# The bf16 copy of the second norm: from a ScalarE cast to a VectorE normalization of its own

**Profile.** The page is one execution under the profiler, slowest core; times in us unless marked ns, Lnnn a source line. Parts: engine busy times, 40 slices in busy tenths (PEclk is TensorE's granted clock), DMA queues, the critical chain, the costliest instruction groups (busy, mean ns, idle before and its releaser), DMA issues.

```text
span 1539.3 us, 21213 instructions; the slowest of 8 cores (1527.8 to 1539.3 us)
## 1 busy us (share of the span) xinstructions
PE 1351.5 (88%) x7883; PEld 652.0 (42%) x7883; DVE 554.8 (36%) x887; ACT 365.0 (24%) x654; POOL 225.5 (15%) x193
## 2 busy tenths in 40 slices
PE   2267895688887999999999999999999999999993
PEld 1134473244444444444444444444444444444441
DVE  5647704687553100014123023123032132032187
ACT  4547523455555311110100100100100100100132
POOL 1022402043322300000000000000000000000067
PEclk9999977698786999999999999999999999999997
DMA  9978305821200894750840930921912913801167
GB/s 236 268 199 252 114 2 144 137 110 68 98 29 29 141 166 64 123 96 1 136 84 1 155 64 7 169 44 25 167 28 40 156 24 57 149 14 28 26 218 234
DMA packets 45522, 157.89 MB, mean 103 GB/s; under 512 B 5360, under 2 KB 16240, under 8 KB 38000
## 3 DMA queue, kind: packets, MB, share of 16 engines
q0 software_dynamic: 31696, 86.72, 35.3%
q1 hardware_dynamic: 13728, 69.83, 13.4%
HBM read 226.48 MB, written 16.78 MB: 158 GB/s over the span
## 4 chain that ended last, share of the span: by engine, by line
PE 76%; DMA 10%; issue 5%; DVE 4%; ACT 4%; POOL 0%; DVEq 0%; POOLq 0%; ACTq 0%; SPq 0%
PE PSA L842 27%; PE PSA L827 25%; PE PSA L569 5%; PE PSA L593 5%; PE PSA L525 4%; DMA arena<-wu 4%; DMA arena<-xb 3%; DMA arena<-we 2%; DMA arena<-wq 2%; PE PSA L518 1%; PE PSA L650 1%; PE PSA L558 1%; PE PSA L745 1%; PE PSA L747 1%; PE PSA L586 1%
## 5 line engine op out<-in xcount | busy, mean ns | idle before, releaser
L842 PE MATMUL PSA<-arena 128*128 128x512 bf16 x2048 | 445.0, 379 | 6.1 <-DVE arena L1024 4.8
L827 PE MATMUL PSA<-arena 128*128 128x512 bf16 x2048 | 443.9, 379 | 2.2 <-ACT arena L1109 1.1
L842 PEld LDWEIGHTS PSA<-arena 128*128 128x128 bf16 x2048 | 200.1, 98 | 249.7 <-issue 10.9
L827 PEld LDWEIGHTS PSA<-arena 128*128 128x128 bf16 x2048 | 200.1, 98 | 244.8 <-issue 4.4
L1035 DVE TENSOR_TENSOR arena<-PSA,arena 128x512 f32<-128x512 f32 x256 | 176.7, 690 | 231.4 <-PE PSA L842 231.3
L1248 ACT ACTIVATE arena<-PSA 128x1024 bf16<-128x1024 f32 x64 | 65.5, 1024 | 771.8 <-PE PSA L827 771.8
L1024 DVE TENSOR_TENSOR arena<-arena 128x1024 bf16<-128x1024 bf16 x64 | 44.3, 692 | 501.2 <-ACT arena L1248 501.2
L593 PE MATMUL PSA<-arena 128*128 128x512 bf16 x384 | 104.2, 400 | 17.8 <-DMA arena<-wq 14.7
L569 PE MATMUL PSA<-arena 128*128 128x512 bf16 x512 | 111.6, 380 | 1.6 <-DMA arena<-we 1.6
L494 POOL DMA_DIRECT2D arena<-wu x59 | 31.3, 530 | 431.5 <-PE PSA L827 431.5
L855 DVE BATCH_NORM_STATS2 stat<-arena 128x6 f32<-128x512 f32 x128 | 78.9, 679 | 28.7 <-DMA arena<-xb 28.7
(11 more groups left out here) (129 smaller groups left out, 984.3 us busy)
## 6 DMA issues: line engine op xcount, KB each, us to landing
arena<-xb SPq DMA_DIRECT2D x40, 1024.0 KB, 11.4
arena<-wu POOLq DMA_DIRECT2D x64, 512.0 KB, 13.9
arena<-wd POOLq DMA_DIRECT2D x8, 4096.0 KB, 30.6
arena<-we POOLq DMA_DIRECT2D x4, 2048.0 KB, 25.7
x1sp<-arena SPq DMA_DIRECT2D x8, 1024.0 KB, 3.9
arena<-x1sp SPq DMA_DIRECT2D x8, 1024.0 KB, 7.8
out<-arena SPq DMA_DIRECT2D x14, 512.0 KB, 3.8
arena<-wq POOLq DMA_DIRECT2D x8, 512.0 KB, 15.2
```

The costliest lines, as they stand in the source:

```text
L827: op = e.matmul(pv(512 * pb, 512), wub[m % NWU][:, k, :], xn2Tv[:, k, 512 * seg:512 * (seg + 1)], start=(k == 0), stop=(k == KD - 1))
L842: op = e.matmul(pv(512 * (4 + c), 512), hv[:, k, 128 * tt:128 * (tt + 1)], wdb[g % 2][:, k, 512 * c:512 * (c + 1)], start=(k == 0), stop=( ...
```

**Old kernel.**

| what | value |
|---|---|
| time, median of 3 runs | 1543.24 us (1541.71 to 1767.36) |
| profiled execution: its own time / its span | 1541.2 us / 1539.3 us (slowest of cores at 1527.8 to 1539.3) |
| busy share: PE, DVE, ACT, POOL | 88%, 36%, 24%, 15% |
| chain that ended last, by engine | PE 76%, DMA 10%, issue 5%, DVE 4%, ACT 4% |
| the 35 steps | about 292 to 495 us of the span |

**Computes.**

```python
x = x + attn(_layernorm(x), ...)          # 16 heads; 48 pooled remote keys and 1024 local ones
h = _layernorm(x)                         # the second norm
logits = h @ gate_w                       # 8 columns, top 2; their sum scales the expert product
y = square(relu(h @ up_w)) @ down_w + (h @ expert_weight) * top2(logits).sum(-1, keepdims=True)
x = x + _layernorm(y) * ln_gamma + ln_beta
```

**Change tried.** VectorE applies the normalization a second time, with a bf16 output, straight from the residual: `rounded` moves from ScalarE's program (a copy of `xn2f`, step 4tt+5) to VectorE's (step 4tt+4, where the float32 norm stood). The float32 norm `second_norm`, from which GpSimd takes its two adds, goes one step back, to 4tt+5. The waits of the copy go with it. GpSimd no longer waits for the bf16 copy, since the float32 norm comes after it on the same engine. For the last tile both stand one behind the other on VectorE.

```diff
@@ gpsimd_program
                 e.tensor_tensor(out=xqt[tt % 3], in0=xqt[tt % 3], in1=betv, op=ALU.add).then_inc(s_x1b)
-                e.wait_ge(s_xn2b, tt + 1)
                 if tt >= 1:
                     e.wait_ge(s_gtr, 8 * tt)
                 e.tensor_tensor(out=xn2lob, in0=xn2f, in1=xn2b, op=ALU.subtract).then_inc(s_lo)
@@ vector_program
-            def second_norm(tt):
+            def rounded(tt):
+
+                n = NT + tt
                 if tt >= 1:
                     e.wait_ge(s_lo, tt)
+                    e.wait_ge(s_gtr, 8 * (tt - 1) + 4)
+                e.wait_ge(s_rstd, n + 1)
+                e.tensor_scalar(out=xn2b, in0=xqt[tt % 3], scalar1=col(mv_c(n)), scalar2=col(rs_c(n)),
+                                op0=ALU.subtract, op1=ALU.mult).then_inc(s_xn2b)
+
+            def second_norm(tt):
                 normalize(NT + tt, xn2f, xqt[tt % 3])
...
                 tt, seg = side(a, 4)
                 if seg == 0:
+                    rounded(tt)
+                if seg == 1:
                     second_norm(tt)
...
+            rounded(7)
             second_norm(7)
@@ scalar_program
-            def rounded(tt):
-
-                e.wait_ge(s_xd, XD + tt + 1)
-                if tt >= 1:
-                    e.wait_ge(s_gtr, 8 * (tt - 1) + 4)
-                    e.wait_ge(s_lo, tt)
-                e.copy(out=xn2b, in_=xn2f).then_inc(s_xn2b)
...
-                tt, seg = side(a, 5)
-                if seg == 0:
-                    rounded(tt)
...
-                if tt == 0:
-                    rounded(7)
```

**After the run.** Change in run time: -1.1%.

The changed kernel takes 1525.85 us (median of four runs; 1524.78 to 1525.96) against 1543.9 us (median of four; 1541.71 to 1767.36). One run of the kernel before, at 1767.36 us, was in a slow state and is left out from here on, which leaves 1543.24 us as its median. The ratio is 0.9887, with a 95% interval of 0.9875 to 0.9899: 1.13% or 17.4 us faster. The profiled execution spans 1523.2 us on its slowest core, where the kernel before spanned 1539.3 us.

A forecast was written before the change was run, and what follows sets the result against it. In the 35 steps no engine is full; late ScalarE or VectorE operations idle TensorE. Saving 12 to 13 us, less 2 us lateness, plus 5 us clock, was put at 16 us (1.0%): 1527 us, range 1516 to 1540.

The forecast's parts named there:

- The direct part: In the steps that held ScalarE's cast: 7 tiles at about 1.8 us saved, 12 to 13 us, less 2 us.
- VectorE's lateness: In the 35 steps: 2 us taken off the saving because VectorE would be late.
- VectorE's price: Bf16 normalization added on VectorE: 1.35 us each like the float32 one, eight of them 10.8 us more.
- where it has room: Steps taking VectorE's added norm: 9.96 us busy in 12.00 us, the norm already in one of two steps.
- The clock: TensorE's stretch at 0.64 behind the cast's gap: 2 us back in each of three widest tiles, 5 us in all.
- The gate's half-rate stretch: Behind the cast's gap: part of the 0.64 clock is the gate's doing and stays; no separate size given.
- The sum: Whole kernel: saving at the cast, less VectorE's lateness, plus clock, together 16 us or 1.0%.
- The later stages: Stages after the 35 steps: TensorE's own, starting earlier by the same amount as was won.
- The rival: VectorE's small scaling waits for both GpSimd passes: 4 us per tile, 28 us lost, 1555 us; chance of slower 0.03.

**Why the prediction was right.**

The cause of the measured 17.4 us is ScalarE's cast of 1.88 us, which stood in program order ahead of evictions for which TensorE waits. That has been shown by putting ScalarE's time back and nothing else: two idle copies of 1.03 and 1.04 us where the cast had been brought the changed kernel to 1544.65 us, 0.19% above the kernel before, and TensorE's waits for those evictions from 2.8 to 13.0 us (12.0 us before the change). The interval sums below are those from one score reading on VectorE to the next, over the seven tiles, medians over the cores.

- **The direct part.** Forecast: 7 tiles at 1.8 us, 12 to 13 us, less 2 us because VectorE would be late, so 10 to 11 us. Measured: the intervals of the steps that held the cast shrink from 45.82 to 34.94 us, 10.9 us, of which about 1.2 us are clock (see the clock below). The net is right but not the terms. The saving per tile is not uniform. Against the kernel before with its gaps in TensorE's work filled, where the matmuls behind them ran at full rate, it is 0.3 us in the first tile, where no transposes stand behind the cast, 1.0 to 1.2 us in the next two, and 1.8 us in the last four, 9.7 us in all. And VectorE's lateness is about nothing: the steps that held its norm before take 34.80 us after and 34.58 us before. That the terms' errors cancel is luck.
- **VectorE's price.** Forecast: one normalization at the 1.35 us of the float32 one, in a step that has room. Measured: 1.35 us for the bf16 one and 1.34 us for the float32 one. VectorE fills its step of 5.1 us nearly to the end, and no more fits: with both norms in one step, that step took 6.30 us and the kernel 1530.54 us, and with the float32 norm first and a VectorE copy to bf16 in the next step it took 1531.57 us. These two kernels won 0.73% and 0.63% over the kernel before, where the change won 1.13%. So the prediction's "where it has room" rests on the spreading of the two norms over two steps, which it named only in part.
- **The clock.** TensorE's matmuls behind the 2.02 us gap ran at half rate, and so did those behind the gate with its small matmuls of 8 columns. Forecast: without the gap, 2 us come back in each of the three widest tiles, 5 us in all (three times 2 us are 6 us; the sum of 16 us goes with 5). Measured: 7.4 us in the intervals behind the cast steps, and about 1.2 us in those of the cast. So this term was too small, and its place was wrong: the second to the sixth tile gave 0.8, 1.6, 2.2, 2.2 and 0.8 us, the last tile nothing. That this is the gap's doing, and not the late eviction's, was shown on the kernel before with eight useless matmuls in the gap: the eviction was as late, but eight matmuls of 512 columns behind it took 1.89 us instead of 3.62 us, the intervals behind lost 6.5 us, those of the cast 1.2 us, and the kernel was 0.43% faster. The gate's half-rate stretch stayed, as forecast; after the change, on core 5, eight such matmuls behind the gate take

```profile
409.85 3.62 PE L524 MATMUL PSA<-arena 128*128 128x512 bf16 x8
```

- **What is given back.** Not forecast: the drain of the 35 steps (from the last unit's scores to the expert product) takes 22.4 us after and 20.4 us before. On six of the eight cores the last steps keep the half rate up to the last gate, where before they had come back to full rate on all eight. The chain of waits shows it on core 5, first before, then after (the same nine matmuls just ahead of the last gate):

```profile
493.81 0.74 PE PSA L780 x9
```

```profile
474.37 1.24 PE PSA L779 x9
```

  The move to VectorE is not needed for it: with the gaps of the kernel before filled by useless matmuls, the drain took 23.2 us. Why the half rate lasts there is open.
- **The sum.** 10.9 and 7.4 us and about 1 us in the other steps make the 19.25 us of the 35 steps; less 2.0 us of drain, 17.2 us. The spans' median fell by 16.65 us; medians over the cores do not add up exactly, and the other stages differ by 0.25 us at most. Forecast were 16 us. That this comes so near is in part luck: the sum had 3.6 us too little for the clock, and the 2 us of the drain were not in it. The later stages did start earlier by what was won and kept their lengths (up and down products 891.85 and 891.7 us).
- **The rival.** Feared were 4 us per tile, if a small scaling on VectorE (128x128, 0.25 us by itself) had to wait for both of GpSimd's passes, which now follow each other. They do follow each other without a gap (on core 5, 399.91 to 404.44 and 404.39 to 408.45 us), but the scaling issued beside the first ended at 404.49 us, as the first was over: 1.14 us long, as it was before (1.15 us), and not held by the second. So it went in the first six tiles, on every core. In the last tile the scaling was issued 0.35 us behind the start of the second pass, and took as long as that pass still ran, 3.76 us:

```profile
454.65 4.05 POOL L467 TENSOR_TENSOR arena<-arena 128x2048 bf16<-128x2048 f32 x1
...
455.00 3.76 DVE L1015 TENSOR_SCALAR arena<-identb,stat 128x128 bf16<-128x128 bf16 x1 [0.18 <-DVE stat L1011]
```

  So the feared wait came once in seven tiles. TensorE's waits list none for the scaling, there or in the other tiles, and the interval that follows is 8.82 us, as long as before.

The Trainium skill, "ScalarE: Activation LUTs", section "What ACT_TABLE_LOAD costs", gives 186 ns plus 0.833 ns per element for an activation with immediate operands. For 2048 elements that is an estimate of 1.89 us. The traces agree: the cast, which they list as CAST and not as ACTIVATE, took 1.88 us.

The Trainium skill, "VectorE: DVE Perf Modes", section "The perf-mode tier table", gives 1227 ns for a copy or scalar operation on 2048 float32 elements in SBUF. The VectorE copy from float32 to bf16 that one experiment used agrees with its 1.21 us; the norm, which has two operands read per partition, took 1.35 us, and the measurement decides.

**What to carry to other kernels.**

An engine that is 24% busy over the span can still be the one that sets the pace: look, in the stage of the change, for a long operation that stands in program order in front of short ones for which the bottleneck waits, and move it to an engine that has room in that very step. Count the room by the step and not by the span: VectorE had room for one pass of 1.35 us per step, and the second in the same step cost 1.1 us per tile. When a gap in TensorE's work is closed, look as well at the rate of the matmuls behind it; here that was some 8 us beside about 10 us of the gaps themselves.

**What the runs showed of the hardware that was not expected.**

An idle time of TensorE of 2.02 us, at the end of 12 us in which it was busy for 9.97 us, was followed by half rate (1.2 GHz) for the next 6 to 7 us (eight matmuls of 512 columns in 3.62 us instead of 1.89 us). With matmuls in the gap, which left 0.62 us of idle time (11.36 us busy of 12 us), the granted clock stayed at 1.00 (2.4 GHz) until the gate.

VectorE gets in between two GpSimd passes that follow each other without a gap: a 128x128 scaling, 0.25 us by itself, took 1.14 us beside the first pass, ended with it, and the second pass did not hold it. In all 48 such cases after the change (six tiles on eight cores) it ended within 0.1 us of the first pass's end. Issued during the second pass, in the seventh tile, it took 3.76 us, to that pass's end.
